# A third one-hot buffer in layer 0's edge stage, and the step masks made by VectorE

**Trace summary.** One profiled execution on the slowest core, in us unless ns is written; L12 is line 12 of the kernel. 1 busy time (PEld: TensorE's weight loads), 2 busy tenths in 40 slices (PEclk: granted clock), 3 DMA queues, 4 the chain that ended last, 5 costly groups with the idle time before them and its releaser, 6 DMA issues. The chain is left out here.

```text
span 2058.2 us, 37579 instructions
## 1 busy us (share of the span) xinstructions
PE 1738.3 (84%) x9590; PEld 1427.6 (69%) x9591; DVE 1286.3 (62%) x4811; ACT 1116.6 (54%) x3149; POOL 974.9 (47%) x1086
## 2 busy tenths in 40 slices
PE   4798888777788379999999686899999999867898
PEld 3456665556655269999999465777777777657898
DVE  6558886667777821111111497999899999975411
ACT  3356666777775323333333252676777777755533
POOL 4647777766662431111111456776677777400000
PEclk7799998989989689999999898999999999978999
DMA  5635554544440555555555344554554545300000
GB/s 156 151 93 145 135 135 132 127 120 118 114 112 1 204 205 184 185 181 180 179 179 177 89 129 109 130 148 120 122 132 132 132 128 133 87 9 6 14 22 25
DMA packets 143568, 251.16 MB, mean 122 GB/s; under 512 B 36577, under 2 KB 98574, under 8 KB 143278
## 3 DMA queue, kind: packets, MB, share of 16 engines
q0 software_dynamic: 44976, 123.30, 23.0%
q1 hardware_dynamic: 89258, 118.28, 18.7%
q10 hardware_dynamic: 9172, 7.75, 1.1%
HBM read 228.38 MB, written 20.85 MB: 121 GB/s over the span
## 5 line engine op out<-in xcount | busy, mean ns | idle before, releaser
L2633 POOL DMA_INDIRECT _and_layer_el_of_sources<-el_table,src_by_step x416 | 397.9, 956 | 165.4 <-issue 93.6
L1741 POOL DMA_INDIRECT xn_of_sources<-h_table,src_by_step x410 | 394.1, 961 | 168.2 <-issue 91.5
L2277 PE MATMUL ps<-xn_of_sources,_mix_sum_weighted_onehot 128*128 128x257 f32 x830 | 279.2, 435 | 22.2 <-DVE edge_sums L1990 17.7
L3196 PE MATMUL ps<-_and_layer_el_of_sources,ance_and_weighted_onehot 128*128 128x257 f32 x832 | 257.8, 397 | 37.1 <-DVE xn_then_edge_sums L2992 31.5
L1075 ACT ACTIVATE experts_hidden_T<-ps,expert_g_b_b 128x128 f32<-128x128 f32 x448 | 127.7, 368 | 270.7 <-PE ps L1118 270.7
L3161 PE MATMUL ps<-combine_and_layer_er,e_and_layer_dst_onehot_T 128*128 x832 | 254.7, 390 | 18.2 <-DMA _and_layer_el_of_sources<-el_table,src_by_step 10.0
L1990 DVE TENSOR_TENSOR edge_sums<-edge_sums,ps 128x257 f32 x393 | 162.1, 413 | 105.1 <-PE ps L2277 81.1
L1118 PEld LDWEIGHTS ps<-experts_xe_T,expert_w 128*128 128x128 f32 x1792 | 211.0, 194 | 5.3 <-DVE experts_xe_T L1041 1.3
L1118 PE MATMUL ps<-experts_xe_T,expert_w 128*128 128x128 f32 x1792 | 211.5, 277 | 1.9 <-DVE experts_xe_T L1041 1.9
L1129 PE MATMUL ps<-expert_w,experts_hidden_T 128*128 x896 | 202.8, 379 | 0.8 <-DVE experts_y_rows L1049 0.8
L3196 PEld LDWEIGHTS ps<-_and_layer_el_of_sources,ance_and_weighted_onehot 128*128 128x128 f32 x832 | 152.7, 195 | 73.1 <-DVE xn_then_edge_sums L2992 44.0
(11 more groups left out here) (473 smaller groups left out, 3178.4 us busy)
## 6 DMA issues: line engine op xcount, KB each, us to landing
expert_w<-in_eW SPq DMA_DIRECT2D x64, 1024.0 KB, 5.0
bine_and_layer_rel_bcast<-rel_by_step_rows SPq DMA_DIRECT2D x104, 128.0 KB
score_mix_sum_rel_bcast<-rel_by_step_rows SPq DMA_DIRECT2D x83, 160.0 KB, 3.2
y_by_slot<-experts_y_rows ACTq DMA_DIRECT2D x56, 128.0 KB, 1.7
_and_layer_el_of_sources<-el_table,src_by_step POOLq DMA_INDIRECT x416, 3.0
xn_of_sources<-h_table,src_by_step POOLq DMA_INDIRECT x415, 2.8
h_table<-xn_and_x SPq DMA_DIRECT2D x5, 642.5 KB
el_table<-_and_layer_el_of_sources SPq DMA_DIRECT2D x5, 642.5 KB, 4.6
```

The lines of the kernel that those rows point to most:

```text
L1741: nc.gpsimd.indirect_dma_start(got[:, g % LANES, j, :], None, S.htab_dram, bass.IndirectOffsetOnAxis(ap=S.srcX[:, g * GROUP + j:g * GROUP ...
L2277: mm(ps[:, sums_bank(m), 0:D + 1], hotw[:, g % 2, j, :], got[:, g % LANES, j, :], start=True, stop=True).then_inc(ph["sums_psum"], 1)
L2633: nc.gpsimd.indirect_dma_start(got[:, g % LANES, j, :], None, S.eltab_dram, bass.IndirectOffsetOnAxis(ap=S.srcX[:, g * FOUR + j:g * FOUR + ...
L3196: mm(ps[:, sums_bank(m), 0:D + 1], hotw[:, g % 2, j, :], got[:, g % LANES, j, :], start=True, stop=True).then_inc(ph["sums_psum"], 1)
```

**Old kernel.**

- median of 3 runs: 2057.68 us (2056.81 to 2062.27)
- the profiled execution: time, span: 2059.98 us, 2058.2 us
- granted TensorE clock, mean: 0.936
- busy: TensorE, VectorE, ScalarE, GpSimd: 84%, 62%, 54%, 47%
- 416 gathers of layer 0 on GpSimd, mean: 0.96 us

**Reference program.**

```python
h = x @ Wv + bv
q = h @ wq + bq
k = h @ wk + bk
e = q[src] + k[dst]
c = jnp.where(e > 0, e, 0.2 * e)
m = jax.ops.segment_max(c, dst, num_segments=n)
ex = jnp.exp(c - m[dst])
attn = ex / jax.ops.segment_sum(ex, dst, num_segments=n)[dst]
out = jax.ops.segment_sum(h[src] * attn[:, None], dst, num_segments=n)
```

**Change tried.** VectorE makes `reached` and `pick` right after `first`, with one operation fewer per chunk; GpSimd no longer does; TensorE waits for VectorE. From group 36 on the weighted one-hots rotate over three buffers, the third in the memory of the k and v features (both now in one tile), and ScalarE waits for the sums of group g - 3.

```diff
-            dve.sem_inc(ph["first_made"], 1)
+            for c in range(EDGE_CHUNKS):
+                own(v.tensor_scalar(reached[:, c, :], step_row[0:EDGE_ROWS, :], first[:, 0, c:c + 1], None, ALU.is_ge))
+            own.wait()
+            for c in range(EDGE_CHUNKS):
+                own(v.scalar_tensor_tensor(pick[:, c, :], step_row[0:EDGE_ROWS, :], first[:, 1, c:c + 1],
+                                           reached[:, c, :], ALU.is_lt, ALU.mult))
+            own.wait()
+            S.picked = own.total
...
-            pool.wait_ge(ph["first_made"], 1)
-            for c in range(EDGE_CHUNKS):
-                g.tensor_scalar(reached[:, c, :], step_row[0:EDGE_ROWS, :], first[:, 0, c:c + 1], None, ALU.is_ge
-                                ).then_inc(ph["reached"], 1)
-                g.tensor_scalar(pick[:, c, :], step_row[0:EDGE_ROWS, :], first[:, 1, c:c + 1], None, ALU.is_lt
-                                ).then_inc(ph["reached"], 1)
-                pool.wait_ge(ph["reached"], 2 * c + 2)
-                g.tensor_tensor(pick[:, c, :], pick[:, c, :], reached[:, c, :], ALU.mult).then_inc(ph["picked"], 1)
...
-            pe.wait_ge(ph["picked"], EDGE_CHUNKS)
+            pe.wait_ge(own_s, S.picked)
...
+    THIRD_HOTW = 36
...
-        hotw = ph.sb("weighted_onehot", [P, 2, GROUP, P])
+        hotw2 = ph.sb("weighted_onehot", [P, 2, GROUP, P])
...
-        kf = ph.sb("k_feature", [P, 2, D])
-        vf = ph.sb("v_feature", [P, 2, 2, P + 1])
+        kv_then_hotw = ph.sb("features_then_onehot", [P, 2 * D + 4 * (P + 1)])
+        kf = kv_then_hotw[:, 0:2 * D].rearrange("p (r n) -> p r n", r=2)
+        vf = kv_then_hotw[:, 2 * D:].rearrange("p (r c n) -> p r c n", r=2, c=2)
+        hotw3 = kv_then_hotw[:, 0:GROUP * P].rearrange("p (j n) -> p j n", j=GROUP)
...
+        def hotw(g, j):
+            k = g % 2 if g < THIRD_HOTW else (g - THIRD_HOTW) % 3
+            return hotw3[:, j, :] if k == 2 else hotw2[:, k, j, :]
+
+        def hotw_used(g):
+            return g - 2 if g < THIRD_HOTW + 2 else g - 3
...
+                if g == THIRD_HOTW + 2:
+                    act.wait_ge(ph["num_psum"], NODE_TILES)
                 if g >= 2:
-                    act.wait_ge(ph["sums_psum"], GROUP * (g - 1))
+                    act.wait_ge(ph["sums_psum"], GROUP * (hotw_used(g) + 1))
```

More of the change, by code:

```diff
@@ L1640, in score_mix_sum_layer0 @@
         xs = tt
-        keys_before_last = hotw[0:1, :, :, :].rearrange("p a j n -> p (a j n)")[:, 0:2 * STEPS].rearrange(
+        keys_before_last = hotw2[0:1, :, :, :].rearrange("p a j n -> p (a j n)")[:, 0:2 * STEPS].rearrange(
             "p (m k) -> p m k", m=2)
@@ L1760, in weigh @@
                 act.wait_ge(ph["weights_ready"], chunk_of[g] + 1)
+                if g == THIRD_HOTW + 2:
+                    act.wait_ge(ph["num_psum"], NODE_TILES)
                 if g >= 2:
-                    act.wait_ge(ph["sums_psum"], GROUP * (g - 1))
+                    act.wait_ge(ph["sums_psum"], GROUP * (hotw_used(g) + 1))
                 for j in range(on_act(g)):
                     k = place[g] * GROUP + j
-                    ins = a.activation(hotw[:, g % 2, j, :], far[:, g % 2, j, :], ACT.Relu,
+                    ins = a.activation(hotw(g, j), far[:, g % 2, j, :], ACT.Relu,
                                        scale=minus[:, chunk_of[g] % 2, k:k + 1],
@@ L1969, in weigh @@
                     k = g * GROUP + j
-                    ins = v.tensor_scalar(hotw[:, g % 2, j, :], S.iota_row[:, :], S.relX[:, k:k + 1],
+                    ins = v.tensor_scalar(hotw(g, j), S.iota_row[:, :], S.relX[:, k:k + 1],
                                           S.weightX[:, k:k + 1], ALU.is_equal, ALU.mult)
@@ L2276, in total @@
                     pe.wait_ge(ph["added"], bank_used(m) + 1)
-                mm(ps[:, sums_bank(m), 0:D + 1], hotw[:, g % 2, j, :], got[:, g % LANES, j, :], start=True, stop=True
+                mm(ps[:, sums_bank(m), 0:D + 1], hotw(g, j), got[:, g % LANES, j, :], start=True, stop=True
                    ).then_inc(ph["sums_psum"], 1)
```

**After the run.** New time over old: 0.9953, so close to no change.

| | before | with the change |
|---|---|---|
| median of 10 runs | 2061.73 us (2056.41 to 2067.76) | 2051.8 us (2048.2 to 2055.7) |
| ratio to before, 95% interval | | 0.9953 (0.9941 to 0.9965), that is 9.7 us less |
| the profiled execution's span | 2058.2 us | 2049.9 us |
| granted TensorE clock, mean | 0.936 | 0.935 |
| last addition to the edge sums starts | 651.6 us | 641.5 us |

All of the gain is made before the end of layer 0's edge stage; 1.3 us of it are gone by the experts, and nothing is won behind them. The forecast was 2043 us in a range of 2034 to 2053 us: the direction and the range held, the size was 9.7 us instead of 15. The forecast started from a median of three runs, 2057.7 us, which ten runs put at 2061.7 us. So the 9.7 us are compared with the 15 us, and not 2051.8 us with 2043 us.

The account below looks back on a forecast made before the run. The prediction took the table for the gathers as the start's new limit and GpSimd's gather every 1.25 us as the edge stage's cap. It summed 2057.7 - 7 (start) - 8 (third buffer) = 2043 us, range 2034 to 2053 us.

Parts of the forecast that it names:

- The start, 7 us forecast: Kernel start: masks on VectorE cost 3.9 us, TensorE begins about 12 us earlier, 8.7 us idle goes; next phase 7 us earlier.
- ScalarE's waits for sums, 24.8 us: Layer 0's edge stage: 17 long waits for sums that free two one-hot buffers; a third buffer takes most away.
- From waits to time: Edge stage from about 350 us: ScalarE's 24.8 us of waits, capped by GpSimd at 17.6 us, become 8 us won.
- way to the other side: VectorE's 3.9 us delay table and gathers, ScalarE's waits for sums become waits for next chunk's weights; about 2062 us.
- GpSimd's 1.25 us per gather as a cap of 17.6 us: Edge stage: GpSimd gathers every 1.25 us regardless; of 33.2 us waits 15.6 us are its own pause, at most 17.6 us winnable.
- Half of the cap, 8 us: Edge stage: TensorE, ScalarE and VectorE also wait for each other elsewhere, so half of 17.6 us counted, 8 us.
- Nothing gives it back: Behind the start: the next phase comes some 7 us earlier and nothing later gives that back.

**Why the prediction was right in direction and too large.**

The kernel got 9.7 us faster (0.9953, interval 0.9941 to 0.9965) where 15 us were forecast. The main cause of the gain: the masks made on VectorE let TensorE begin 10.8 us earlier and end the first phase earlier. With the masks moved alone, the kernel took 5.6 us less (0.9973, 0.996 to 0.9986). The third buffer is the other part. Alone it is worth 6.4 us by the times (0.9969, 0.9954 to 0.9983) and about 4 us by its trace, and on top of the masks 4.1 us by the ratios (0.9953 against 0.9973, whose intervals just overlap). The times can't say which of the two parts is the larger.

The main cause of the shortfall: the third buffer took away 16.8 us of ScalarE's waits for sums, as intended, and the kernel won 4 to 6 us by it, where 8 us were forecast. ScalarE's first one-hots of a chunk still stop for 23.5 us, for weights that VectorE copies only behind its fifth addition. With that copy moved ahead of the addition, the same kernel took 15.1 us less than before in place of 9.7 us (0.9927, 0.9906 to 0.9949). How large this cost is shows best with two buffers, where the same move won 8 us and the intervals lie apart (0.9934, 0.9913 to 0.9955, against 0.9973).

Step by step:

- **The start, 7 us forecast.** The mechanism was right: VectorE's idle time of 8.7 us went, and the masks took 3.9 us there without delaying the table, because VectorE lost a wait and two blocked operations at the same time. Mis-sized was the term: 5.6 us by the times. Counted from VectorE's first operation to the next phase's first gather, the two traces with masks on GpSimd have 49.7 and 48.6 us, the five with masks on VectorE and early gathers have 44.0 to 45.1 us, 4.5 us less in the mean. As forecast, the phase now ends with its five early gathers: without them the next phase began 2.6 us earlier, counted the same way. The forecast had them end near 51 us, where its rows give 44.0 + 5 x 1.25 = 50.3 us; they ended at 49.3 us. But the 7 us put the next phase's first gather at 51.6 us, close behind them, and it came 3.1 us behind them, at 52.40 us.
- **Part of the visible difference was chance.** The first addition came 8.8 us earlier in the trace of the change than in that of before. With the third buffer alone, where the instructions up to there are the same as before, it came 2.7 us earlier too. Just ahead of it the trace of before has four matmuls of the k and v projection that took 3.63 us, and 1.98 us with the change; from 118 to 128 us the granted clock was 0.83, from 112 to 122 us with the change 1.00. So one start taken from another overstates this part.
- **ScalarE's waits for sums, 24.8 us, of which the third buffer was to take most.** It did: none is left. But 8.0 us of them, in two waits, were for the chunk's weights in truth. In one of these the sum was there by 371.15 us, the weights at 371.87 us, and ScalarE began at 371.96 us, and with three buffers that wait was still 3.82 us. With the other waits for weights, 25.7 us before and 23.5 us with the change lay at a chunk's start. So all waits ahead of the one-hots fell from 42.5 to 23.5 us (340 to 600 us).
- **From waits to time.** This is the step that failed: the forecast priced the third buffer by sums of waits, ScalarE's 24.8 us and GpSimd's 17.6 us, halved to 8 us, and no such sum measures here what the end of the waits is worth. The 16.8 us bought 4.1 us on top of the masks and 6.4 us alone, by the ratios. The converse holds too: with masks on VectorE, two buffers and the copy of the weights moved ahead, ScalarE waited 37.4 us, hardly less than the 40.2 us without that move, and the kernel was 8 us faster (0.9934 against 0.9973). With three buffers the same move brought the waits to 8.6 us and the kernel to 2044.7 us. The forecast had the weights only as its way to the other side, as a wait that would take the place of the sums. That did not come: the wait was there before and did not grow.
- **GpSimd's 1.25 us per gather as a cap of 17.6 us.** As a bound it was not reached; as a mechanism it was wrong. With 73 gathers of 410 left out the stage was about as long (518.8 us from the first addition to the last, against 521.7 and 519.7 us in two traces with all of them) and the kernel no faster (0.9965, 0.995 to 0.9979). GpSimd's row of gathers without long waits kept up with the lanes that TensorE freed, and did not set the pace.
- **Half of the cap, 8 us.** The half was a guess for the waits among TensorE, ScalarE and VectorE. The value, 4.1 us on top of the masks, is a quarter of the cap. That the 9.7 us lie inside the range of the forecast is owed in part to the width of the range, which stood for 5 to 24 us less.
- **Nothing gives it back.** Nearly so: 10.1 us at the last addition of the edge stage were 8.8 us at the first matmul with the experts' weights in the two traces. Where the 1.3 us went was not tried.

The Trainium skill, SBUF — State Buffer, "SBUF: two separate sides", says that a VectorE operation with two SBUF inputs and a GpSimd operation that reads SBUF take a shared pair of ports in turn, each for its whole length. The trace agrees for GpSimd's product of two masks: a dot product of VectorE beside it took 1.28 us instead of 0.41 us. For GpSimd's comparison of one tile with a scalar the traces are mixed. Beside one (20.46 to 21.80 us) two dot products that began at 21.01 and 21.35 us took 0.41 us each. But beside a dot product the next comparison took 1.76 us instead of 1.34 us, and with the third buffer alone a dot product beside such a comparison took 0.74 us. Spans on GpSimd are rough, so this stays open.

What stays open: how much of the 8 us that the early copy won with two buffers (0.9934 against 0.9973) is shorter waiting at the chunks' starts, and how much less waiting elsewhere. At one chunk the wait was 0.83 us shorter (3.17 us for 4.00 us). The gain lies in the 12 chunks behind about 340 us, and 12 x 0.83 = 10 us would be enough, as an estimate. What sets the pace of the stage, now that GpSimd's gathers and the sum of ScalarE's waits are ruled out, was not found. Whether the third buffer is still worth anything with the early copy is not shown either: 1.5 us by the ratios (0.9927 and 0.9934, with overlapping intervals), 6.7 us by one pair of traces.

**What to carry to other kernels.**

A wait for two things is charged to one of them: before a buffer is added for it, look in the timeline at what ended within a tenth of a microsecond of the start of the waiting operation. Here that was a small copy behind a long wait in VectorE's queue, and moving it one place forward gained 8 us with two buffers and 5.4 us with three, about as much as the buffer or more. The sum of an engine's waits is not what their end is worth: 16.8 us of them bought 4 to 6 us here. And an engine that issues at its steady pace is not thereby the limit; leaving out a fifth of most groups' gathers told that.

**What the runs showed of the hardware that was not expected.**

- When the first loads land varies from run to run: VectorE's first operation began between 8.39 and 10.28 us in eight traces, and the first phase moved with it. A difference of up to 2 us at the start of one pair of traces can be this alone.
- The granted clock fell to 0.83 in a stretch of ten microseconds before the change and was 1.00 in the answering stretch with it, where TensorE was busy 9.35 and 9.70 us of 10. In the ten microseconds ahead TensorE had been busy 8.85 us at a granted clock of 0.97, and 8.26 us at 1.00. Four matmuls took 3.63 us in the one and 1.98 us in the other, which is nearly the ratio of the two levels, 1.2 and 2.4 GHz.
- Beside a GpSimd operation with two inputs a VectorE operation with two inputs took 1.28 us instead of 0.41 us, twice in the trace of before (1.28 and 1.26 us), so that the masks cost VectorE less than their 3.9 us once GpSimd no longer made them.
